# Unit 9 and what follows it run by query tile in an eight-core decoder kernel; two software loads tied to other maximum rows

### What is the reference?

```python
x = x + L0_attn(layernorm(x))                   # rotary, causal
x = x + L0_xattn(queries=ctx, keys=values=layernorm(x))
x = x + L0_ffn(layernorm(x))                    # gated, int weights
x = x + L1_attn(layernorm(x))                   # alibi, causal
x = x + L1_xattn(layernorm(x), ctx, ctx, group_prob=fside, mask)
x = x + L1_ffn(layernorm(x))

def L1_xattn(...):
    logits = q @ k.T / sqrt(dh) + (1 - mask) * -1e9
    out = (softmax(logits) * group_prob) @ v
    return out @ wo + wo_b

def bitlinear(x, w):                            # L1_ffn = bitlinear(gelu(bitlinear(x, w1)), w2)
    scale = 127 / max(|x|, axis=-1)
    return (clip(round(x * scale), -128, 127) / scale) @ ternary(w).T
```

### Which lines change?

Unit 9 and what comes behind it by query tile, two loads tied to other rows.

With `SPLIT = (9,)`, unit 9 has eight groups, four head groups for its first query tile and then four for the second. `save`, `gather` and `norm_o` take one tile each; `turn_o`, `take_o`, `out` and `add` run once for each tile, and so do `stats`, `rstd`, `norm`, `xmax`, `xround`, `turn_q` and `take_q` of unit 11. `hidden` of a tile depends on that tile alone. Apart from this, the mask load waits for the maximum rows of group (2, 0) in place of `out` of unit 0, the third integer weight load waits for those of (3, 1) in place of (2, 1), and the table `HURRY` has other numbers for all units, which gives other orders on all engines.

```diff
+SPLIT = (9,)
+def is_split(n):
+    return n in SPLIT
+def is_split_front(n):
+    return n - 2 in SPLIT
+def pieces(split):
+    return [(t,) for t in range(TH)] if split else [()]
+def tiles_in(piece):
+    return piece or range(TH)
+def groups_of(n):
+    return range(TH * G if is_split(n) else G)
+def heads_of(g):
+    return g % G
+def query_tiles(n, g):
+    return [g // G] if is_split(n) else list(range(TH))
+def search_chunks(n, g=0):
     chunks = []
-    for qt in range(TH):
+    for qt in query_tiles(n, g):
...
-GROUPS = [(n, g) for n in ATT_UNITS for g in range(G)]
+GROUPS = [(n, g) for n in ATT_UNITS for g in groups_of(n)]
...
-TURNS = [(n, g, i) for n in ATT_UNITS if is_weighted(n) for g in range(G) for i in range(TH * HG)]
+TURNS = [(n, g, i) for n in ATT_UNITS if is_weighted(n) for g in groups_of(n) for i in range(HG * len(query_tiles(n, g)))]
...
-QUIET = [(1, 1), (1, 3), (2, 1)]
+QUIET = [(1, 1), (1, 3), (3, 1)]
+MASK_QUIET = (2, 0)
...
-    HURRY = {**{("front", n): v for n, v in {10: -150600, 0: 100, 1: 343900, 2: 137800, ...
+    HURRY = {**{("front", n): v for n, v in {10: -4100, 11: 3300, 0: 15200, 1: 598300, ...
...
-        op(("load_mask",), "pool", 1500, [("out", 0)], late=6000)
+        op(("load_mask",), "pool", 1500, [("max_rows", *MASK_QUIET)], late=6000)
...
-        ready = ("load_x", n) if back < 0 else ("add", back)
-        op(("stats", n), "dve", 950, [ready, ("norm", n - 1) if n else None])
-        op(("rstd", n), "pool", 980, [("stats", n)])
-        op(("norm", n), "dve", 652, [("rstd", n), ("turn_x", back) if back >= 0 else None])
+        for pc in pieces(is_split_front(n)):
+            part = len(tiles_in(pc)) / TH
+            ready = ("load_x", n) if back < 0 else ("add", back, *pc) if is_split_front(n) else ("add", back)
+            op(("stats", n, *pc), "dve", 250 + 700 * part, [ready, ("norm", n - 1) if n else None])
+            op(("rstd", n, *pc), "pool", 980, [("stats", n, *pc)])
+            op(("norm", n, *pc), "dve", 652 * part, [("rstd", n, *pc), ("turn_x", back) if back >= 0 else None])
...
-        op(("turn_o", n), "pe", 490, [("norm_o", n, g) for g in range(G)], drain=("take_o", n))
-        op(("take_o", n), "act", act(512), [("turn_o", n)] + ([("out", prev)] if prev is not None else []))
-        op(("out", n), "pe", 1830, [("take_o", n)], drain=("add", n))
-        op(("add", n), "dve", dve(512), [("out", n), ("residual", n)])
+        for pc in pieces(is_split(n)):
+            part = len(tiles_in(pc)) / TH
+            gs = [g for g in groups_of(n) if query_tiles(n, g) == list(tiles_in(pc))]
+            op(("turn_o", n, *pc), "pe", 490 * part, [("norm_o", n, g) for g in gs], drain=("take_o", n, *pc))
+            op(("take_o", n, *pc), "act", act(512 * part), [("turn_o", n, *pc)] + ([("out", prev)] if prev is not None else []))
+            op(("out", n, *pc), "pe", 1830 * part, [("take_o", n, *pc)], drain=("add", n, *pc))
+            op(("add", n, *pc), "dve", dve(512 * part), [("out", n, *pc), ("residual", n)])
...
-            op(("xmax", n), "dve", 1450, [("norm", n), ("scale_w",)])
-            op(("xround", n), "dve", 985, [("xmax", n)] + ([("turn_q", n - 1)] if half else []))
-            op(("turn_q", n), "pe", 430, [("xround", n)], drain=("take_q", n))
-            op(("take_q", n), "act", act(512), [("turn_q", n)])
+            for pc in pieces(is_split_front(n)):
+                part = len(tiles_in(pc)) / TH
+                op(("xmax", n, *pc), "dve", 350 + 1100 * part, [("norm", n, *pc), ("scale_w",)])
+                op(("xround", n, *pc), "dve", 985 * part, [("xmax", n, *pc)] + ([("turn_q", n - 1)] if half else []))
+                op(("turn_q", n, *pc), "pe", 430 * part, [("xround", n, *pc)], drain=("take_q", n, *pc))
+                op(("take_q", n, *pc), "act", act(512 * part), [("turn_q", n, *pc)])
...
-                    op(("hidden", n, t, c), "pe", 500, [("take_q", n), ("quant_w", 0, 2)], drain=("gelu", n, t, c))
+                    op(("hidden", n, t, c), "pe", 500, [("take_q", n, *self.piece(n, t)), ("quant_w", 0, 2)], drain=("gelu", n, t, c))
```

```diff
+                columns = self.query_range(query_tiles(n, g) if is_split(n) else ())
+                nc.scalar.activation(self.o_sum[:, no % 2, columns], self.acc[:, columns], ACT.Copy).then_inc(done, 1)
```

More of the change, by code:

```diff
@@ L143, in last_scores, with values_with @@
     return [("scores", *last_cell(n), i) for i in range(2)]
+def values_with(turn):
+    n, g, i = turn
+    return ("values", n, g, query_tiles(n, g)[i // HG])
 def weighted_by_dve(i):
@@ L191 @@
              **dict.fromkeys(("project_v", "take_v"), "v")}
[L192 to L199, removed]
+    HURRY = {**{("front", n): v for n, v in {10: -4100, 11: 3300, 0: 15200, 1: 598300, 2: -3200, 3: -2900, 6: 200, 7: 535300, 9: 75700}.items()},
+             **{("k", n): v for n, v in {0: 54900, 1: 400, 2: -30400, 3: 9200, 6: 2200, 7: -2300, 8: 574700, 9: 191400}.items()},
+             **{("merge", n): v for n, v in {0: 589400, 1: -200, 2: 3100, 3: -6200, 4: -28700, 6: 500, 7: 2000, 8: 15000, 9: 800}.items()},
+             **{("other", n): v for n, v in {10: -723300, 11: -177000, 0: -1600, 1: -500, 2: -156800, 3: 48200, 4: 300, 6: -56500, 7: -2500, 8: 8500, 9: 78300}.items()},
+             **{("q", n): v for n, v in {0: 145400, 1: -9900, 3: -400, 6: 192500, 7: 423600, 8: 193000, 9: 566600}.items()},
+             **{("search", n): v for n, v in {0: -8400, 3: -100, 6: -100, 7: 1400, 8: 600}.items()},
+             **{("v", n): v for n, v in {0: -108000, 1: -35400, 2: -4900, 3: -651600, 6: -248000, 7: 500, 8: -347700, 9: 2000}.items()},
+             **{("weights", n): v for n, v in {0: -4100, 1: -6000, 2: -3500, 3: 300, 6: -6200, 7: -1300, 8: -1300}.items()}}
     TABLE, SWITCH = {"exp": "exp", "keep": "exp", "silu": "silu", "gelu": "gelu"}, 1300
@@ L304, in attention @@
         stacked = [("slopes", n)] + [("stack", m, x, part) for part in range(3) for x, ms in (("q", [n]), ("k", key_units(n))) for m in ms]
-        for g in range(G):
+        for g in groups_of(n):
             no = GROUP_NO[n, g]
+            share = len(query_tiles(n, g)) / TH
             old = GROUPS[no - 4] if no >= 4 else None
-            chunks = search_chunks(n)
+            chunks = search_chunks(n, g)
             for i, (qt, keys, heads) in enumerate(chunks):
@@ L313, in attention @@
                    + ([("neg", *old)] if old and not is_weighted(old[0]) else [])
-                   + ([("keep", *old, k) for k in range(len(chunks))] if old and is_weighted(old[0]) else []))
+                   + ([("keep", *old, k) for k in range(len(search_chunks(*old)))] if old and is_weighted(old[0]) else []))
             before_values = [("save", *GROUPS[no - 1])] if no else []
@@ L359, in weighted, with piece @@
                 op(("weigh_p", n, g, i), "pool", 200 + pool(S), [("take_w", n, g, i), ("load_g",)])
-        for qt in range(TH):
-            op(("values", n, g, qt), "pe", T * 4 * P / 2.4 + 145, [("weigh_v" if weighted_by_dve(h) else "weigh_p", n, g, HG * qt + h) for h in range(HG)] + [("take_v", m) for m in key_units(n)]
-               + ([("values", n, g, qt - 1)] if qt else before_values))
+        for k, qt in enumerate(query_tiles(n, g)):
+            op(("values", n, g, qt), "pe", T * 4 * P / 2.4 + 145, [("weigh_v" if weighted_by_dve(h) else "weigh_p", n, g, HG * k + h) for h in range(HG)] + [("take_v", m) for m in key_units(n)]
+               + ([("values", n, g, qt - 1)] if k else before_values))
+    @staticmethod
+    def piece(n, t):
+        return (t,) if is_split_front(n) else ()
     def gated(self, n, act, dve, pool):
@@ L615, in high, with tile_range, query_range @@
         return self.top[:, b].bitcast(BF16).rearrange("p t a (h w) -> p t a h w", w=2)[:, :, :, :, 1]
+    @staticmethod
+    def tile_range(piece):
+        return slice(piece[0], piece[0] + 1) if piece else slice(0, TH)
+    @staticmethod
+    def query_range(piece):
+        return slice(piece[0] * P, piece[0] * P + P) if piece else slice(0, HALF)
     def bank_of(self, *op):
@@ L805, in query_tile @@
     @staticmethod
-    def query_tile(n, i):
-        first = P * (TH * half_of(n) + i // HG)
+    def query_tile(n, g, i):
+        first = P * (TH * half_of(n) + query_tiles(n, g)[i // HG])
         return slice(first, first + P)
@@ L980, in dve_program @@
                         dve.wait_ge(*self.ended("norm", n - 1))
-                for t in range(TH):
+                for t in tiles_in(op[2:]):
                     ins = nc.vector.bn_stats(self.bn[:, t, :], self.x[:, TH * half_of(n) + t, :])
@@ L1043, in dve_program @@
                 if no >= 4 and is_weighted(GROUPS[no - 4][0]):
-                    last = self.last([("keep", *GROUPS[no - 4], k) for k in range(len(search_chunks(n)))])
+                    last = self.last([("keep", *GROUPS[no - 4], k) for k in range(len(search_chunks(*GROUPS[no - 4])))])
                     if self.unmet(dve, *last):
```

(63 more changed lines are left out.)

102 lines of the change are left out of this document (54 added, 48 removed).

### What did one profiled run look like?

One profiled execution on the slowest core, in us unless ns is written; L12 is line 12 of the kernel. 1 busy time (PEld: TensorE's weight loads), 2 busy tenths in 40 slices (PEclk: granted clock), 3 DMA queues, 4 the chain that ended last, 5 costly groups with the idle time before them and its releaser, 6 DMA issues.

```text
span 360.1 us, 7540 instructions; the slowest of 8 cores (355.0 to 360.1 us)
## 1 busy us (share of the span) xinstructions
PE 320.5 (89%) x2858; PEld 210.6 (58%) x2858; DVE 268.9 (75%) x619; ACT 217.8 (60%) x486; POOL 92.1 (26%) x92
## 2 busy tenths in 40 slices
PE   1765999999997999999999989999999999997374
PEld 0553576664552345477888755664667877774243
DVE  4579847867795796424542899996899999996775
ACT  2323457566576668860452285468979999993442
POOL 1373122400030000101523120010165766662100
PEclk9996899999998999999999999999999999998859
DMA  6975555464067000304265651003000300000001
GB/s 182 137 177 145 135 137 131 46 132 60 4 161 165 2 5 3 117 4 149 57 162 135 233 148 32 3 3 88 5 2 2 90 2 0 3 2 3 0 0 60
DMA packets 32608, 26.31 MB, mean 73 GB/s; under 512 B 3714, under 2 KB 31010, under 8 KB 32546
## 3 DMA queue, kind: packets, MB, share of 16 engines
q1 hardware_dynamic: 30716, 23.72, 25.2%
q0 software_dynamic: 1856, 2.10, 3.9%
HBM read 13.87 MB, written 0.52 MB: 40 GB/s over the span
## 4 chain that ended last, share of the span: by engine, by line
PE 70%; DVE 12%; ACT 9%; issue 3%; DMA 3%; POOL 1%; SPq 0%; ACTq 0%; DVEq 0%
PE bank L1289 11%; PE acc L1357 10%; PE e L1314 9%; PE e L1328 7%; PE bank L1257 6%; PE bank L1389 4%; PE bank L1376 4%; PE acc L1348 3%; PE bank L1398 3%; ACT probs_area L884 3%; ACT gated_area L899 2%; PE bank L1364 2%; PE e L1317 2%; PE bank L1293 2%; DMA ident<-in_ident 2%
## 5 line engine op out<-in xcount | busy, mean ns | idle before, releaser
L884 ACT ACTIVATE probs_area<-e 128x512 f32<-128x512 f32 (+1 forms) x160 | 82.4, 553 | 34.8 <-PE e L1314 19.0
L1055 DVE TENSOR_REDUCE top<-bank 128x1 f32<-128x512 f32 (+3 forms) x152 | 90.8, 653 | 13.4 <-PE bank L1293 7.1
L1289 PE MATMUL bank<-ks,qs 98*128 98x512 bf16 (+3 forms) x256 | 71.3, 353 | 6.5 <-DMA qs<-in_slopes 6.5
L1314 PE MATMUL e<-qs,ks 101*128 101x256 bf16 (+1 forms) x320 | 54.8, 266 | 3.4 <-DMA qs<-mrows 2.5
L799 POOL TENSOR_TENSOR probs_area<-probs_area,gT 128x512 f32<-128x512 f32 x32 | 41.6, 1301 | 42.1 <-ACT probs_area L906 42.1
L1357 PE MATMUL acc<-probs_area,v 128*32 128x256 f32 (+1 forms) x640 | 48.3, 373 | 0.0
L1052 DVE CUSTOM_DVE_ANT_0 bank<-bank,mneg 128x512 f32<-128x512 f32 x64 | 42.9, 710 | 3.7 <-PE bank L1289 3.7
L899 ACT ACTIVATE gated_area<-bank,top 128x512 f32<-128x512 f32 x64 | 44.3, 709 | 2.0 <-DVE top L1052 1.9
L1314 PEld LDWEIGHTS e<-qs,ks 101*128 101x128 bf16 x320 | 25.0, 98 | 30.9 <-ACT probs_area L884 11.0
L1289 PEld LDWEIGHTS bank<-ks,qs 98*128 98x128 bf16 x256 | 24.3, 102 | 27.8 <-issue 12.3
L1328 PE MATMUL e<-ident,gated_area 128*128 128x128 f32 x256 | 36.5, 278 | 0.2 <-ACT probs_area L906 0.2
(11 more groups left out here) (114 smaller groups left out, 514.2 us busy)
## 6 DMA issues: line engine op xcount, KB each, us to landing
qs<-parts_q SPq DMA_DIRECT2D x48, 128.0 KB, 2.4
ks<-parts_k SPq DMA_DIRECT2D x48, 128.0 KB, 2.5
weights<-in_w_attn SPq DMA_DIRECT2D x8, 512.0 KB, 5.5
ffn_area<-in_w SPq DMA_DIRECT2D x2, 1024.0 KB, 7.9
bias_row<-in_b_attn SPq DMA_DIRECT2D x4, 256.0 KB, 7.7
gT<-in_gT SPq DMA_DIRECT2D x1, 1024.0 KB, 5.2
ffn_area<-in_w_down POOLq DMA_DIRECT2D x1, 768.0 KB, 12.3
x<-in_x SPq DMA_DIRECT2D x2, 256.0 KB, 4.9
```

Source lines behind the costliest of these rows:

```text
L884: nc.scalar.activation(self.probs[:, u % PROBS, 2 * i:2 * i + 2, q0:], self.e[(2 * u + i) % E_BANKS][:, :, q0:], ACT.Exp, scale=ISCALE).th ...
L1055: ins = nc.vector.tensor_reduce(out, bank[:, 0:keys * len(heads)].rearrange("p (h c) -> p h c", c=keys), AX.X, ALU.max)
L1289: ins = mm(bank[:, k * keys:(k + 1) * keys], self.qs[0:K_SEARCH, half_of(n), h, qt * P:(qt + 1) * P], self.ks[0:K_SEARCH, attention_of(n) ...
L1314: ins = mm(e[:, hh, q0:], self.ks[0:K_ALL, attention_of(n) % 2, h, kt * P:(kt + 1) * P], self.qs[0:K_ALL, half_of(n), h, q0:], start=hh == ...
```

### How long did it take before?

| what | value |
|---|---|
| median of 3 runs | 362.59 us (361.5 to 362.94) |
| the profiled execution: its own time | 361.91 us |
| the profiled execution: span of the slowest core (core 3) | 360.1 us |
| spans of the 8 cores | 355.0 to 360.1 us |
| mean granted TensorE clock of the cores | 0.962 to 0.976 |
| busy, core 3: PE / DVE / ACT / POOL | 89% / 75% / 60% / 26% |
| chain that ended last: PE / DVE / ACT / issue / DMA | 70% / 12% / 9% / 3% / 3% |

### Did it help?

The edit saved 1.1% of the run time.

| | before | after |
|---|---|---|
| median of 10 runs | 362.62 us | 357.90 us (356.94 to 359.86) |
| ratio | | 0.9893, 95% interval 0.9867 to 0.9920 |
| profiled execution: its own time, span of the slowest core | 361.91, 360.1 us | 357.75, 355.9 us (core 2) |
| spans of the 8 cores, their median | 355.0 to 360.1, 357.0 us | 352.9 to 355.9, 353.6 us |

The kernel became faster by 1.1%. The ratio is that of the means, 358.0 and 361.9 us, a gain of 3.9 us; the two medians lie 4.7 us apart.

The account below looks back on a forecast made before the run. Full engines bound the kernel up to about 320 us, so the gain had to come from the tail, where engines take turns: 362.6 - 7 + 2.5, about 358; predicted 358.0 us, 8 times in 10 between 353.0 and 362.8.

Parts of the forecast that it names:

- Waits for the projection and for gelu: In the tail, VectorE's idle 4.65 us for unit 9's output projection and 1.46 us for unit 11's first gelu: 4 and 1 us gained.
- The first tile's projection, norm and quantization can run among the attention of the second tile: With unit 9 split, this gives unit 11's first tile rounding work ready for VectorE's gaps in the tail.
- The clock: TensorE's halved clock in the tail slows two or three products and turns on the chain; about 2 us come back.
- Small operations: Four more normalizations with reciprocals, about 2 us of VectorE, and a second maximum and scale chain, perhaps 1 us: 2 to 3 added.
- New order and moved loads: In the stages before the tail, full whatever the order: worth nothing in the mean.
- The rival that gelu would mix with the exponentials: Two extra 1.28 us table loads and gaps from a starved TensorE give 366 us; slower by over 0.5% had chance 0.13.

### Why was the prediction right in its size, and where its steps went wrong?

The measured outcome is 357.9 us, ratio 0.9893 (0.9867 to 0.9920); 358.0 us was forecast. The main cause is that VectorE no longer waits behind the last values matmuls of unit 9, the last products of the probabilities with the values. On core 0 its waits there fell from 6.8 to 1.9 us, its busy time rose from 20.73 to 22.34 us, and the end, the stretch from the last values to the end of the span, shrank from 30.7 to 27.9 us in the median of the cores. With the earlier order and the loads of before and only the split and what follows it taken over, that stretch was 27.9 us too, and a core's mean span 2.1 us shorter than before; with the new earlier order and the whole end it was 30.8 us and the gain 0.2 us. Against a core's mean span of 357.3 us before, the whole change gained 3.4 us.

**Waits for the projection and for gelu, forecast 4 and 1 us: borne out.** On core 0 the wait of the addition fell from 3.6 to 0.2 us, and the wait of 1.5 us for the first gelu of unit 11 is gone. The forecast read 4.65 us on the slowest core, where half-clock matmuls had lengthened the wait; it was 3.6 us on six of eight cores. Neither part of the split did it alone. With only the projection and the front split, VectorE waited 2.4 to 4.0 us for the last group instead, and the ratio was 0.9969; with only the groups split, it waited 3.8 us or more for the whole projection, and a core's mean span was about 2 us longer than before. Both of these kernels also had another order of unit 10's layer norm and quantization, so their times are not the price of the missing part alone.

**"The first tile's projection, norm and quantization can run among the attention of the second tile": wrong in the changed kernel.** The first tile's projection starts at 326.18 us on core 2, when the last values matmuls end at 326.24. It fills the time in which the second tile's last group is saved, turned and normalized. With the first tile's normalizations, projection and addition moved forward, about 9 us ahead of the last values, the kernel was slower than the change, with a ratio of 0.9960: the stage (from unit 8's first masked maximum to the last values) grew from 78.2 to 79.5 us and the end did not shrink. Part of that is a normalization of unit 10 which this order put beside GpSimd's multiplications, where it took 1.77 us in place of 0.76, and the first tile's norm did not come early. Whether the chain as forecast would pay in another order is open.

**The clock, forecast 2 us back: wrong.** The forecast added the clock beside the waits as slow products on the chain, but what can be seen of its cost before lies inside those waits. All eight cores ran the first product of the second ternary matrix at half clock (1.2 GHz), in 1.87 us, and VectorE had no wait for it. On cores 1 and 3 the clock had already been halved for turns and hidden products ahead of the projection: VectorE waited 4.4 and 4.7 us for the projection in place of 3.6, and the end took 31.6 and 31.8 us in place of 30.7. Unit 11's hidden products, which fed the awaited gelu, ran at half clock on all cores too (core 0: eight in 3.57 us, where four took 1.03 at full clock); their share of the wait of 1.5 us is open, as no core had them at full clock. The change did not lift the clock by much either: that of the end on core 0 was 0.83 before and 0.88 after, and half-clock ternary products took 1.89 us after and 1.87 us before. After, the slow products lie on most cores beside VectorE's rounding steps and cost nothing: with a granted clock of 0.88 on core 0 and 0.94 on core 4 the end took 27.87 and 27.85 us. Only on core 2, where the clock was 0.50 from 345 to 350 us and the last products fell into that stretch, did VectorE wait 3.4 in place of 1.7 us, and the end took 29.66 us:

```profile
326.24:355.90 29.66, 16.65 (x99) 10.24 (x99) 22.45 (x64) 12.24 (x18) 1.71 (x4) 0.81 0.06 18
```

Core 4 for comparison, the same stretch and work:

```profile
325.25:353.10 27.85, 14.76 (x99) 8.95 (x99) 22.36 (x64) 12.25 (x18) 1.71 (x4) 0.94 0.06 19
```

The Trainium skill ("TensorE: Matmul & The Clock Gate", Terms) puts the penalty at about the throttled time times one minus the granted ratio. An estimate by it: a mean clock of 0.81 over 29.66 us is 11.3 us at half clock and 5.6 us of penalty, 0.94 over 27.85 us is 1.7 us; the two ends differ by 1.8 us, not by 3.9, so for the time of this kernel the rule gave an upper bound.

**Small operations, forecast 2 to 3 us added: borne out in the sum.** In the end VectorE has 1.6 us more work and about 0.5 us more in short gaps. In the stage it has none more (73.44 us before, 73.43 after), but the normalization ahead of unit 10 took 0.9 us less there in its new place, away from GpSimd's multiplications, which hides as much added work. With the old earlier order and the split, the stage was 0.7 us longer than before (77.5 and 76.8 us). Together that is 2.8 us. The multiply of a normalization went from 0.29 only to 0.22 us when its columns were halved, and the row maximum from 0.68 us for 512 columns to 0.42 for 256. The Trainium skill ("VectorE: DVE Perf Modes", The TRN2 errata) says that operations which read SBUF pay a fixed extra latency for each instruction. The row maximum agrees: from its two durations, an estimate of 0.16 us does not depend on the columns.

**New order and moved loads, forecast nothing: true alone, wrong together with the split.** The order alone gave 0.2 us of the mean core span and a ratio of 0.9964 (0.9936 to 0.9991); the change with the old load places had 0.9917 (0.9886 to 0.9949), which can't be told from the change. The two parts do not add up, however: 2.1 and 0.2 us alone, 3.4 us together (3.2 with the old load places, timed beside the parts). The missing 1 us lies ahead of the last values, by the lengths of the end; which operations make it is open.

So 5 us of waits were read rightly and measured at 4.9, and 2.5 us of added work were charged where 2.8 came. That makes the 2.1 us which the split gave with the old earlier order. The 2 us of clock did not come on top of the waits, and 1.3 us came that were forecast at nothing, from the order together with the split. That these two misses nearly cancelled is luck, and so is part of the hit of 0.1 us: the medians fell by 4.7 us, the means behind the ratio by 3.9. The rival that gelu would mix with the exponentials did not happen: both kernels have four loads of a function table in the whole span of core 2, the last of them at 330.97 us in the change, behind the last exponential.

### What carries over to other kernels?

Where a dependent chain starts only when the last piece of a full stage is done, split both the stage's last groups and the chain: in the orders tried here either alone left the wait, in another place. Then let the first piece of the chain run while the last one drains. Putting it earlier lost time in the one order tried, as a full stage has little room to give away. When an order moves, look at the duration of the operations that moved as well as at their waits: one normalization cost 0.9 us more or less by what ran beside it. Date a stage's start by the work done ahead of it as well as by the clock time, since a stage that begins earlier can have inherited operations.

### What did the runs show of the hardware?

TensorE's clock was granted core by core and differed between runs of one kernel: behind the last values it was 0.81 on core 2 and 0.94 on core 4 in the same execution. Its price depended on whether VectorE waited for the products that fell into the slow stretch: nothing at 0.88 against 0.94, 1.8 us at 0.81.

Some VectorE operations took longer while GpSimd multiplied beside them. A normalization of 256 columns took 0.41 us alone and up to 1.4 us beside such a multiplication, and a scale step of two columns 1.24 us in place of 0.23. The multiplication by the weights, which reads PSUM, kept its 0.69 us beside them.
